# State-space stage of a one-core layer stack: input norm factors for all rows ahead of the loop, second norm's root on ScalarE, routing weights in PSUM, and side work in other slots

**Profiler page.** The page is one execution under the profiler, slowest core; times in us unless marked ns, Lnnn a source line. Parts: engine busy times, 40 slices in busy tenths (PEclk is TensorE's granted clock), DMA queues, the critical chain, the costliest instruction groups (busy, mean ns, idle before and its releaser), DMA issues.

```text
span 1503.0 us, 18705 instructions
## 1 busy us (share of the span) xinstructions
PE 1202.3 (80%) x6584; PEld 864.5 (58%) x6584; DVE 1102.1 (73%) x1494; ACT 802.0 (53%) x1130; POOL 841.2 (56%) x556
## 2 busy tenths in 40 slices
PE   4677888977969779787787559999366988899888
PEld 2254565755646567565566437777255666676555
DVE  2499999999999999999998211111246896977882
ACT  2657685775856858657564123333134545545442
POOL 1488888997989989889798221010475430200000
PEclk9799998998979989899886669999755999999999
DMA  4545424243251352423422122332110000000000
GB/s 145 201 173 195 163 113 173 92 172 147 97 195 64 121 201 90 183 110 119 172 90 86 42 65 92 96 103 78 42 39 25 20 24 15 15 8 15 15 15 22
DMA packets 61695, 143.92 MB, mean 96 GB/s; under 512 B 7719, under 2 KB 42935, under 8 KB 49318
## 3 DMA queue, kind: packets, MB, share of 16 engines
q1 hardware_dynamic: 55590, 128.84, 24.2%
q0 software_dynamic: 6016, 13.94, 2.8%
HBM read 122.01 MB, written 21.50 MB: 95 GB/s over the span
## 4 chain that ended last, share of the span: by engine, by line
PE 29%; DVE 11%; POOL 6%; issue 5%; ACT 2%; DMA 1%; POOLq 0%; DVEq 0%; ACTq 0%
PE pE L1450 6%; PE pH L1441 6%; PE pO L1515 3%; PE pD L1562 2%; POOL gx L681 2%; PE pG L1547 2%; DVE hs L991 2%; POOL dB L621 2%; DVE pv L1241 1%; ACT xnB L919 1%; PE pD L1558 1%; DVE stB L1171 1%; PE pP L1530 1%; PE pY L1292 1%; PE pU L1552 1%
## 5 line engine op out<-in xcount | busy, mean ns | idle before, releaser
L621 POOL TENSOR_TENSOR dB<-wu,brep 128x1024 f32<-128x1024 f32 x256 | 598.7, 2375 | 33.8 <-DVE hs L991 32.8
L991 DVE TENSOR_TENSOR_SCAN hs<-dA,dB 128x1024 f32<-128x1024 f32 x256 | 567.9, 2269 | 24.5 <-POOL dB L621 7.6
L740 ACT ACTIVATE dA<-dl,A 128x1022 f32<-128x1022 f32 x256 | 284.9, 1115 | 157.7 <-DVE hs L991 156.4
L1292 PE MATMUL pY<-ident,hs 128*128 128x128 f32 x2048 | 283.4, 290 | 60.3 <-DVE yzT L1052 33.3
L1292 PEld LDWEIGHTS pY<-ident,hs 128*128 128x128 f32 x2048 | 252.3, 151 | 107.4 <-DVE yzT L1052 41.0
L704 POOL TENSOR_TENSOR rsB<-veB,halfs 128x4 f32<-128x4 f32 x16 | 16.2, 1013 | 250.3 <-DVE nmB L1179 250.3
L1356 PE MATMUL pJ<-xnT,w_tap 128*128 128x512 f32 x256 | 117.8, 603 | 6.6 <-ACT zs L819 2.7
L870 ACT ACTIVATE he<-pH,b 128x512 f32<-128x512 f32 x96 | 65.9, 687 | 106.6 <-PE pH L1441 105.5
L669 POOL DMA_DIRECT2D slots_out<-ye x24 | 18.1, 756 | 172.1 <-DVE ye L1150 163.9
L656 POOL DMA_INDIRECT slots_in<-xn,sidx x64 | 64.2, 1002 | 69.4 <-DVE gwt L1121 55.3
L1441 PE MATMUL pH<-xeT,w 128*128 128x512 f32 x192 | 89.3, 609 | 1.6 <-DVE xeT L1144 1.6
(11 more groups left out here) (183 smaller groups left out, 1926.7 us busy)
## 6 DMA issues: line engine op xcount, KB each, us to landing
brep<-b_rows SPq DMA_DIRECT2D x96, 1024.0 KB, 4.8
slots_in<-xn SPq DMA_DIRECT2D x12, 512.0 KB, 9.5
xe<-slots_in SPq DMA_DIRECT2D x24, 256.0 KB, 3.2
slots_out<-ye POOLq DMA_DIRECT2D x24, 256.0 KB, 2.5
xres<-in_L_attn_x_dram SPq DMA_DIRECT2D x8, 512.0 KB, 4.1
w<-in_L_ffn_w_dram SPq DMA_DIRECT2D x16, 256.0 KB, 3.0
out_dram<-xres SPq DMA_DIRECT2D x16, 256.0 KB, 2.3
slots_in<-xn,sidx POOLq DMA_INDIRECT x64
```

What stands on the lines that cost most here:

```text
L621: pool.tensor_tensor(dB[i % NM][:, :], wu[g.par][:, h, :], brep[n // 2 % NR][:, n % 2, :], ALU.mult).then_inc(m_mul, 1)
L740: act.activation(dA[i % NA][:, :, 1:L], dl[g.par][:, h, :].rearrange("p (b t) -> p b t", b=SEQ)[:, :, 1:L], ACT.Exp, scale=A[:, N * h + n: ...
L991: dve.tensor_tensor_scan(hs[i % NB][:, :], dA[i % NA][:, :, :].rearrange("p b t -> p (b t)"), dB[i % NM][:, :], 0.0, ALU.mult, ALU.add).th ...
L1292: last = pe.matmul(pY[:, k, :], hs[i % NB][:, k * 128:(k + 1) * 128], ident[:, :], is_transpose=True, start=(i % N == 0 and k % 4 == 0), s ...
```

**Starting point.**

- median of 3 runs: 1501.91 us (1500.97 to 1502.63)
- profiled execution: 1504.82 us, span 1503.0 us
- VectorE busy over the span: 1102.1 us (73%)
- GpSimd busy over the span: 841.2 us (56%)
- ScalarE busy over the span: 802.0 us (53%)
- TensorE matmul busy over the span: 1202.3 us (80%)
- VectorE busy, 180 to 280 us: 99.06 of 100 us
- GpSimd busy, 180 to 280 us: 88.72 of 100 us
- ScalarE busy, 180 to 280 us: 70.05 of 100 us
- TensorE matmul busy, 180 to 280 us: 87.87 of 100 us
- scans `hs` x256: 567.9 us, mean 2269 ns
- products `dB` x256: 598.7 us, mean 2375 ns

**Reference program.**

```python
x = x + ssm(_layernorm(x))            # stage of the change
def ssm(x):                           # d_inner 256, d_state 16
    xh, z = jnp.split(x @ W_in + b_in, 2, axis=-1)
    xh = _silu(causal_conv4(xh, conv_w) + conv_b)
    B = (xh @ W_x + b_x)[..., 16:]
    delta = softplus(xh @ W_dt + b_dt)
    # per channel and state, over time: h = exp(delta*A)*h + delta*B*xh ; y = sum over states of h
    y = (scan(...) + xh * D) * _silu(z)
    return y @ W_out + b_out
x = x + moe(_layernorm(x))            # its norm, router and row scatter run in the same stage
def moe(x):
    probs = jax.nn.softmax(x @ router_w.T, axis=-1)   # 8 experts, top 1, capacity 1536
    ...                                # expert MLP, later stage
x = x + attention(_layernorm(x))       # later stage
x = x + swiglu(_layernorm(x))          # later stage
def _layernorm(x, eps=1e-5): return (x - mean(x)) / jnp.sqrt(var(x) + eps)
```

**Modification.**

- `nst` and `npow` leave the slots. VectorE takes the statistics of all 8 pairs ahead of its first scan (the first pair, the set-up of the weights, then the other seven). ScalarE makes the inverse roots as exp(-0.5 ln(var + eps)) in two calls (first pair, other seven), GpSimd the two small products. The set-up of ScalarE that needs the weights moves to its first `ue` job, and waits there for the statistics of all pairs.
- The loads of `x` are all issued at once, each with its own semaphore, in place of one after the other.
- The inverse root of the second norm is made on ScalarE (`prs`, Ln and Exp); `ppow` keeps two small products on GpSimd.
- The router's exponentials and `sc` are kept in the PSUM bank of the logits, in place of SBUF, and the bank is handed on by `oh` in place of `lm`.
- All slot tables and the set of jobs in the first bank are new. Among them: `dw0` (deltas and `wu` of the first half) on VectorE goes from slot 23 to 26, `idx` comes ahead of `dw1`, three scatters stand in slot 0 in place of two.
- `w_tap` is made earlier in the set-up.

```diff
-        stat = sb("stat", [128, KT, 6])
-        mv = sb("mv", [128, KT, 2])
-        veps = sb("veps", [128, KT])
-        mr = sb("mr", [128, KT])
-        epsc = sb("epsc", [128, KT])
-        negs = sb("negs", [128, KT])
-        rstd = sb("rstd", [128, KT])
-        nmr = sb("nmr", [128, KT])
+        stat = [sb(f"stat{i}", [128, KT, 6]) for i in range(2)]
+        mv = sb("mv", [128, TILES, 2])
+        epsc = sb("epsc", [128, 1])
+        negs = sb("negs", [128, TILES])
+        nmean = sb("nmean", [128, TILES])
+        lnv = sb("lnv", [128, TILES])
+        rstd = sb("rstd", [128, TILES])
+        nmr = sb("nmr", [128, TILES])
...
-        for a, names in [(3, "nst npow"), (2, "nn0 nn1 nn2 nn3 nt0 nt1 xn0 xn1"),
+        for a, names in [(2, "nn0 nn1 nn2 nn3 nt0 nt1 xn0 xn1"),
...
-        PE_SIDE = {0: "xh0", 1: "xh2", 2: "y1a", 3: "z1", 5: "xh1", 6: "y1b", 7: "z3", 9: "xh3", 10: "z2", 11: "z0 out0", 12: "out1", 13: "uD0",
-                   14: "dt0", 15: "dt1", 17: "nt0", 20: "dt2", 22: "b0 b1 nt1", 24: "pt1", 25: "pt0", 26: "lg", 27: "dt3", 28: "y0a", 30: "cum uD1",
-                   31: "y0b"}
-        ACT_SIDE = {1: "nn1", 3: "nn0 ue0", 5: "ue2", 6: "c1a", 7: "ze1", 8: "ue1", 9: "c1b", 10: "ze3", 12: "nn3", 13: "ue3", 14: "ze2", 15: "ze0",
-                    16: "us zsilu", 17: "nn2", 19: "de0 de1", 20: "se0", 21: "xn0", 22: "sl0", 23: "pn3 pn2 de2", 24: "pn1 be0", 25: "be1",
-                    26: "xn1 pn0", 27: "px1", 28: "px0", 31: "ex de3 se1 sl1 c0a c0b"}
-        DVE_SIDE = {0: "yz1", 7: "nst", 15: "edge res0", 16: "res1", 17: "pst", 18: "yz0", 23: "dw0", 30: "lm", 31: "oh dw1 idx"}
-        POOL_SIDE = {0: "sc0 sc6", 3: "sc2", 10: "sc4", 14: "sc3 sc1", 17: "ppow", 20: "sc7 sc5", 21: "npow"}
-        FIRST_BANK = "xh0 y1a xh1 y1b z2 out0 dt0 nt0 dt2 b0 nt1 pt1 lg y0a cum y0b".split()
-        PARTS = {"nst": "nst_s nst", "npow": "npow_v npow_r npow_m npow", "us": "u0 u1", "dw0": "delta0 w0", "dw1": "delta1 w1",
-                 "pst": "pst_s pst", "ppow": "ppow_v ppow_r ppow_m ppow", "lm": "mx lm", "oh": "sm pr eq ms oh incl carry",
+        PE_SIDE = {0: "xh0", 1: "xh1", 2: "y1b", 3: "z1", 6: "z0", 8: "y1a xh2", 10: "z3", 11: "z2", 12: "xh3 out0", 13: "out1", 14: "uD0 nt0",
+                   15: "dt0 nt1", 17: "dt1", 20: "b0", 22: "b1", 24: "dt2 pt1", 25: "pt0", 26: "lg", 27: "dt3", 28: "cum y0b", 30: "uD1", 31: "y0a"}
+        ACT_SIDE = {0: "nn0", 2: "ue0", 5: "ue1 nn1", 7: "ze1", 8: "c1b", 9: "ze0", 11: "ue2 c1a", 13: "ze3", 14: "nn3 ze2 nn2", 16: "ue3",
+                    17: "us zsilu xn0", 18: "prs", 19: "xn1", 20: "de0", 21: "de1", 22: "se0", 24: "sl0", 25: "pn1", 26: "pn3 be1 be0 pn2",
+                    27: "pn0 de2 px1", 28: "px0", 29: "ex", 31: "de3 se1 sl1 c0a c0b"}
+        DVE_SIDE = {0: "yz1", 16: "res0 edge", 17: "res1 pst", 18: "yz0", 26: "dw0", 29: "lm", 30: "oh", 31: "idx dw1"}
+        POOL_SIDE = {0: "sc1 sc2 sc6", 1: "sc0", 8: "sc4", 13: "sc5", 18: "sc7", 20: "sc3", 22: "ppow"}
+        FIRST_BANK = "y1b y1a z2 out0 dt0 b0 pt1 lg y0b".split()
+        PARTS = {"us": "u0 u1", "dw0": "delta0 w0", "dw1": "delta1 w1",
+                 "pst": "pst_s pst", "prs": "prs_l prs", "ppow": "ppow_m ppow", "lm": "mx lm", "oh": "sm pr eq ms oh incl carry",
                  "idx": "oc rank base kept lost srow sidx grow gidx gw"}
 
         def in_order(side):
             return [n for slot in sorted(side) for n in side[slot].split()]
 
         PE_START = "nt0 nt1 | xh0 xh1 xh2 xh3 b0 b1 dt0 dt1 nt0 nt1 dt2 dt3"
-        ACT_START = "nn0 nn1 nn2 nn3 xn0 xn1 | ue0 ue1 ue2 ue3 us be0 be1 de0 de1 se0 sl0 nn0 nn1 nn2 nn3 xn0 xn1"
-        DVE_START = "nst | nst | edge dw0 nst"
-        POOL_START = "npow | npow | npow"
+        ACT_START = "nn0 nn1 xn0 nn2 nn3 xn1 | ue0 ue1 ue2 ue3 us be0 be1 de0 de1 se0 sl0 nn0 nn1 nn2 nn3 xn0 xn1"
+        DVE_START = "edge dw0"
         ACT_LATE = {1: "de2 de3", 2: "se1", 3: "sl1"}
         DVE_LATE = {5: "dw1"}
...
-                         (POST_DVE, "out0 res0 out1 res1 lg lm cum oc")]:
+                         (POST_DVE, "out0 res0 out1 res1 lg oh cum oc")]:
             pairs = pairs.split()
             EMPTIED.update({job: (S, by) for job, by in zip(pairs[::2], pairs[1::2])})
 
         def bank(name):
             return pJ[name not in FIRST_BANK][:, :]
+
+        def routed(name, part):
+
+            return bank(name)[:, part * KT * E:(part + 1) * KT * E].rearrange("p (k e) -> p k e", e=E)
...
-            with sp.Fori(1, G) as g:
-                sp.wait_ge(s_x, 16 * g)
-                sp.dma_start(xres[:, bass.ds(g * KT, KT), :], tiles(x)[:, bass.ds(g * KT, KT), :]).then_inc(s_x, 16)
+            for g in range(1, G):
+                sp.dma_start(xres[:, g * KT:(g + 1) * KT, :], tiles(x)[:, g * KT:(g + 1) * KT, :]).then_inc(s_x[g], 16)
...
-            def powers(S, q, name, m, ve, rs, mr_, nm):
-
-                own = lambda part: pool.wait_ge(S.sem, S.upto(q, name + part))
-                done = lambda i: i.then_inc(S.sem, 1)
-                done(pool.tensor_tensor(ve[:, :], m[:, :, 1], epsc[:, :], ALU.add))
-                own("_v")
-                done(pool.tensor_tensor(rs[:, :], ve[:, :], half, ALU.pow))
-                own("_r")
-                done(pool.tensor_tensor(mr_[:, :], m[:, :, 0], rs[:, :], ALU.mult))
-                own("_m")
-                done(pool.tensor_tensor(nm[:, :], mr_[:, :], negs[:, :], ALU.mult))
+            pool.wait_ge(s_nst, 2)
+            pool.tensor_tensor(nmean[:, 0:KT], mv[:, 0:KT, 0], negs[:, 0:KT], ALU.mult).then_inc(s_nmr, 1)
+            pool.wait_ge(s_nrs, 2)
+            pool.wait_ge(s_nmr, 1)
+            pool.tensor_tensor(nmr[:, 0:KT], nmean[:, 0:KT], rstd[:, 0:KT], ALU.mult).then_inc(s_nmr, 1)
+            pool.wait_ge(s_nst, 2 * G)
+            pool.tensor_tensor(nmean[:, KT:TILES], mv[:, KT:TILES, 0], negs[:, KT:TILES], ALU.mult).then_inc(s_nmr, 1)
+            pool.wait_ge(s_nrs, 4)
+            pool.wait_ge(s_nmr, 3)
+            pool.tensor_tensor(nmr[:, KT:TILES], nmean[:, KT:TILES], rstd[:, KT:TILES], ALU.mult).then_inc(s_nmr, 1)
 
             def side(q, name):
...
                 if name == "ppow":
                     pool.wait_ge(POST_DVE.sem, POST_DVE.upto(q, "pst"))
                     if q.least(1):
+                        pool.wait_ge(POST_POOL.sem, POST_POOL.upto(q - 1, "ppow"))
                         for i in range(4):
                             pool.wait_ge(POST_ACT.sem, POST_ACT.upto(q - 1, f"pn{i}"))
-                    powers(POST_POOL, q, name, mv2, veps2, rstd2, mr2, nmr2)
+                    pool.tensor_tensor(nmean2[:, :], mv2[:, :, 0], negs[:, 0:KT], ALU.mult).then_inc(POST_POOL.sem, 1)
+                    pool.wait_ge(POST_POOL.sem, POST_POOL.upto(q, "ppow_m"))
+                    pool.wait_ge(POST_ACT.sem, POST_ACT.upto(q, "prs"))
+                    pool.tensor_tensor(nmr2[:, :], nmean2[:, :], rstd2[:, :], ALU.mult).then_inc(POST_POOL.sem, 1)
...
-            run_groups(pool, main, side, POOL_SIDE, lead=3, start=POOL_START)
+            run_groups(pool, main, side, POOL_SIDE, lead=3)
...
-            act.wait_ge(s_w, 16 * NW)
             act.preload_act_table_set("natural_log_exp_and_others")
-            act.activation(A[:, :], c_alog, ACT.Exp).then_inc(s_A, 1)
-            act.wait_ge(s_A, 1)
-            act.mul(A[:, :], A[:, :], -1.0)
-            act.wait_ge(s_ident, 1)
-            for h in range(NH):
-                last = act.activation(diagD[h][:, :], ident[:, :], ACT.Copy, scale=c_D(h))
-            last.then_inc(s_A, 1)
-            act.wait_ge(s_A, 2)
             act.wait_ge(s_cst, 1)
-            act.wait_ge(s_dA0, 1)
+
+            def inverse_root(a, b, S):
+                act.activation(lnv[:, a:b], mv[:, a:b, 1], ACT.Ln, bias=epsc[:, 0:1], scale=1.0).then_inc(S, 1)
+                act.wait_ge(S, 1 if a == 0 else 3)
+                act.activation(rstd[:, a:b], lnv[:, a:b], ACT.Exp, scale=-0.5, bias=0.0).then_inc(S, 1)
+
+            act.wait_ge(s_nst, 2)
+            inverse_root(0, KT, s_nrs)
+
+            def weights_ready():
+                act.wait_ge(s_w, 16 * NW)
+                act.activation(A[:, :], c_alog, ACT.Exp).then_inc(s_A, 1)
+                act.wait_ge(s_A, 1)
+                act.mul(A[:, :], A[:, :], -1.0)
+                act.wait_ge(s_ident, 1)
+                for h in range(NH):
+                    last = act.activation(diagD[h][:, :], ident[:, :], ACT.Copy, scale=c_D(h))
+                last.then_inc(s_A, 1)
+                act.wait_ge(s_A, 2)
+                act.wait_ge(s_dA0, 1)
+                act.wait_ge(s_nst, 2 * G)
+                inverse_root(KT, TILES, s_nrs)
+                act.preload_act_table_set("silu_and_others")
...
+                    if j == 0 and not q.least(1):
+                        weights_ready()
+                    act.wait_ge(s_set, 6)
...
+                if name == "prs":
+                    act.wait_ge(POST_DVE.sem, POST_DVE.upto(q, "pst"))
```

(99 more changed lines are left out.)

**Forecast.** The prediction took VectorE to set the pace of the scan stage, with GpSimd close behind. 4 us per pair over 8 pairs gave -32 us and the start 0, so 1502 - 32 = 1470 us, range 1450 to 1492.

**Outcome.** Run time stayed within half a per cent, up by 0.26%.

The kernel after the change takes 1505.9 us in the median (16 runs, 1502.8 to 1507.8) against 1501.9 us of the kernel before (16 runs): a ratio of 1.0026, 95% interval 1.0017 to 1.0035. The forecast was 1470 us. The kernel before, run again beside the experiments, took 1502.4 and 1504.0 us in the median, so differences of 2 us between kernels of different sets are not read here.

What follows compares the result with a forecast made beforehand.

Steps and rivals of the forecast that it cites:

- the 6.5 us per pair: VectorE in the scan stage: input norm's statistics (2.3 us), most of `sc`'s 3.5 us and some 0.7 us of `oh` leave.
- the sum: Whole kernel: 1502 - 32 = 1470 us, with the start counted as 0.
- 4 us per pair, 8 pairs, -32 us in the loop: Scan stage: of 6.5 us per pair leaving VectorE, 4 us come through, over 8 pairs -32 us.
- The wait of `sc`: VectorE, scan stage: most of `sc`'s 3.5 us per pair is waiting on SBUF access, gone with operands in PSUM.
- The rival: Scan stage: both `dl` of every pair held 8.5 us, +6.5 us per pair, 1554 us; slower overall given 0.07.
- a milder form: Scan stage: milder version of the longer `dl` holds, about 1515 us; slower overall given 0.07.
- The start was counted as 0: Start: ScalarE's first convolution eviction some 5 us later, offset by about -5 us at the first product.
- The other half of the step: Start: the first product no longer waits for the root, about -5 us.

**Why the prediction was wrong.**

**What it got right.** That VectorE sets the pace of the scans, that statistics and GpSimd's roots lie on the loop and can leave it, and that the idle start can hold the work. With both moved ahead, but all slot tables, the PSUM bank set and the SBUF routing weights as before the change, the kernel takes 1469.7 us, and its loop 728.1 us in place of 761.5. That this equals the forecast of 1470 us is chance: more than half of the 6.5 us per pair that the forecast started from was to come from routing weights in PSUM, which that kernel doesn't have, and its first scan is 7.6 us late and the end of the stage 6.2 us shorter, which the sum had both at nothing.

**The step that failed: 4 us per pair, 8 pairs, -32 us in the loop.** It was measured at -0.6 us. The step put the new slots at nothing, without a reason. They are the main cause of the outcome: with the routing weights in SBUF in both, the kernel with the new slot tables and bank set took 1508.7 us and the one with the old ones 1469.7 us. Most of it hangs on one meeting: the 12-column VectorE instruction that corrects the convolution's edges (`u/edge`) now comes in the middle of a run of GpSimd's products, is held to the run's end and takes 5.97 us in place of 0.14 to 2.3, in five pairs. With a single scatter of GpSimd moved from slot 18 to 15, so that it ends that run, `u/edge` takes 1.37 us, the loop 740.4 us in place of 760.9 and the kernel 1483.6 us in place of 1505.9: 22.3 us back from one entry of a table. Per pair 4.6 us of hold go there (5.97 - 1.37), 23 us in five pairs; the loop gets 20.5 us shorter.

**The wait of `sc` was counted as its own price.** The forecast took 3.5 us per pair off the kernel because the router's small product waits that long in SBUF and would not in PSUM. It doesn't in PSUM (207 ns). But with it back in SBUF in the changed kernel the time was 1508.7 us against 1505.9, as the next SBUF instruction was then let through (`incl` 292 ns in place of 1562); and with the old slots the same SBUF instruction took 545 ns. The length of a hold belongs to the moment, not to the instruction.

**The rival had the cause, but the wrong instruction.** The strongest way to the slower side was that without GpSimd's pauses for the roots both `dl`, the 1024-column products of the step sizes, would be held for 8.5 us each, 1554 us, or 1515 us in a milder form. Longer holds did come, and ate the gain, but in `u/edge`, `wu` (2.24 us in place of 1.22), `base` and `incl`; `dl` fell to 1.41 us in the mean. Of these the hold of `wu` does come from the missing roots: in the kernel before it ran beside one in 1.23 us; between products it takes 3.26 us, and 3.25 us with the old slots as well. All held time went from 63 to 75 us, where the sum needed it to fall by some 20 (32 us less the 2.25 us of statistics that leave each of five pairs).

**The start was counted as 0 and cost 9.5 us.** The forecast put ScalarE's first eviction of the convolution 5 us later; it came 11 us later (33.87 against 22.82 us). The loads weren't the limit: VectorE takes 2.3 us of statistics per pair, and seven pairs one after the other end at 31.8 us. With that wait alone put off to the second pair's normalisation, the first scan is at 60.96 us in place of 72.08 and the kernel takes 1493.7 us. The other half of the step, that the first product no longer waits for a root, gave 1.8 us of the 5 counted: there `wu` is ready at 55.5 us and the first scan starts at 60.96 us, in the kernel before they stand at 55.3 and 62.61 us.

**The end of the stage wasn't counted and gave 5.9 us.** The last pair's normalisation no longer waits for two late scatters and for the root on GpSimd: 1 us from the statistics in place of 7.

**What the hold is.** The Trainium skill (SBUF — State Buffer, Who interferes with whom) says that a VectorE instruction with two SBUF inputs contends with a GpSimd instruction that reads SBUF. By the same section of the Trainium skill one with at most one SBUF input does not, outside the modes in which it uses both ports for one operand. The Trainium skill (SBUF — State Buffer, Summary: rules for kernel authors) says that the second to issue fully blocks until the first finishes. The traces agree on who is held: `u/edge`, `dl`, `wu`, `sc` and `incl` read two SBUF operands beside products that read SBUF, and `sc` with its first operand in PSUM took 207 ns. The 256 scans have `dA` in PSUM and only `dB` in SBUF, and run beside the products at 2266 ns, unheld. The traces agree too that it goes both ways: two products that met `dl` and `wu` took about 1 us longer each than the 2.32 us of the others. In one point they go further: `u/edge` let two more products start ahead of it.

**Open.** A held instruction is sometimes let in at the seam between two products: `dl` and `wu` often, 0.4 and 2.0 us after they start, and `u/edge` in an early pair too (1.20 us at 212 us of the kernel after, 1.24 us twice in the kernel before). In the five pairs of the steady loop `u/edge` isn't, and waits for the end of the run. What decides it wasn't found; a semaphore instruction on GpSimd between all products did not change it (`u/edge` 6.2 us, kernel 1510.7 us). Of the 14 us that remain between one scatter moved (1483.6 us) and all old slots (1469.7 us), 12.3 us lie in the loop. The held time is nearly the same in both (54 and 53 us), but VectorE's idle time falls from 28.2 to 18.1 us, and its waits for ScalarE's `dA` in it from 19.2 to 7.3 us. So most of that rest is waiting for ScalarE and not holds; which slot or bank makes it wait wasn't tried. Nor was the kernel with the old slots and the later roots run, where the 11 us of the start would be the next to gain.

**What to carry to other kernels.**

When two engines hold each other up at a shared resource, a wait inside an instruction is a property of the meeting and not of the instruction: taking the instruction away, or making it immune, can move the hold to the next one, so count such a wait as a gain only where a run shows it. If a change also shifts slot tables, ask for every small instruction of the pacing engine what the other engine does at that moment; end the other engine's run (by a scatter or a wait for a buffer) where the small instruction comes, and measure, since GpSimd's old table alone, which put its scatters just ahead of the small instruction, made the kernel 17.7 us slower (1523.6 against 1505.9 us). Change the placement apart from the work: moved work and new slots in one step hid a gain of 32 us behind a loss of about the same size. And work moved ahead of a loop should gate only what needs it: here one wait put at the first use in place of the first eviction moved the first scan 11 us earlier.

**What was unexpected of the hardware.**

- A 12-column VectorE instruction (0.17 us alone) was held for 5.8 us, through the rest of one GpSimd product and two more whole ones, and for 7.1 us behind a scatter and three products. In these pairs it came through when GpSimd turned to a scatter or had to wait for a buffer.
- A scatter just ahead of the products didn't help it when it started 0.2 us before the scatter's end: it waited for the next three products. Yet `wu`, started in the middle of a scatter, ran beside it in 1.22 us (at 361.3 us of the kernel after).
- `base`, with one SBUF input, was held as well (2.13 us in place of 0.16), to the end of the product beside it. The Trainium skill (SBUF — State Buffer, Who interferes with whom) names `tensor_scalar` among the operations that can take the shared pair; the trace agrees.
